# Splitting the eight gelu chunks of the feed-forward into four and four instead of six and two

## The chip, the cores and the metric

The kernel runs on one core of one Trainium2 chip. The time is the device time of one launch in microseconds (us); a profile of one launch lies beside it. In the rows and in the text PE is TensorE, DVE is VectorE, ACT is ScalarE, POOL is GpSimd and SP is the queue that issues most of the transfers.

## The reference

One layer of an audio encoder over 16 sequences. Each has 375 frames of 256 features, of which 369 positions remain after the first stage. All arrays are float32.

```
h  = concat(x[:, o:o+369] for o in (0, 3, 6)) @ tokW.T + tokb
n  = layernorm(h)
gate, u = split(n @ Wi.T)                      # 384 channels each
u  = causal depthwise convolution(u), 4 taps
forget, inp = split(u @ Wg.T + bg)
alpha = exp(-8 softplus(base) sigmoid(forget)); beta = sqrt(1 - alpha^2 + 1e-6)
state[t] = alpha[t] state[t-1] + beta[t] sigmoid(inp[t]) u[t]
h  = h + (gelu(gate) * state) @ Wo.T
n  = layernorm(h)
g  = gelu(n @ binarized(w1).T + b1)            # 1024 features
out = h + g @ binarized(w2).T + b2
```

binarized(w) is the sign of w times the mean of |w| over a row.

## The kernel before

**Layout.** A sequence is worked on with its 369 positions either along the free dimension (features on 128 partitions, in chunks of 128) or as three tiles of 123 positions on partitions. The 1024 features of the feed-forward are eight chunks of 128, so `g` is 128 x 8 x 369.

**Two-part numbers.** TensorE multiplies in a reduced float32 format (`fp32r`). Each operand is therefore held as a high part (a rounded copy, made by ScalarE) and a low part (the operand less its high part, made by VectorE), and products are summed over the pairs of parts. For the feed-forward's second product these are `g_h` and `g_l`. The binarized weights are signs (`w_sign` in the rows), which need one part only.

**The pipeline.** There is no scheduler: each engine has one program written out by hand, and they meet in counting semaphores. The 16 sequences are staggered, so that step `i` of the loop holds the recurrence of sequence `i`, the feed-forward of sequence `i-1` and the first stages of sequence `i+1`. TensorE's order in a step is: `C_forget` and `C_input` (the two halves of u @ Wg, 54 matmuls), transposes of sequence `i-1`, `A` (the first product, sequence `i+1`), `E` of part 0 (gelu chunks 0 and up, four matmuls a chunk), the transposes of `xn1` of sequence `i+1`, `E` of part 1, `B` (n @ Wi), `D` (@ Wo, three tiles of nine matmuls), `F` (@ w2).

**The parts.** `PART` names which gelu chunks form part 0 and part 1. It sets four things in steps 1 to 14: where the transposes stand inside `E`; how many chunks `ffn_hi` (L510, ScalarE) and `ffn_low` (L775, VectorE) do in each of their two instructions; how `ffn_gelu` divides its chunks; and where `F` waits. `F` has its wait for the low part of a part (`g_lo`) inside the loop over the parts:

```
for k, (a, b) in enumerate(parts(n)):
    pe.wait_ge(g_lo, 2 * n + k + 1)
    for t in (0, 2):
        split_product(ffn_tile(n, t), ffn_pairs(t, a, b), a == 0, b == KF)
split_product(ffn_tile(n, 1), ffn_pairs(1, 0, KF)).then_inc(ffn_done, 1)
```

Tiles 0 and 2 of positions are done with part 0, then with part 1; tile 1 follows with all eight chunks. A chunk is two matmuls per tile (`g_h` and `g_l`).

**ScalarE's order** in the second half of a step: eight gelus, `y_h` (L523), `g_h` of part 0 (L510), one gate gelu (L443, waits until `B` has ended), three last taps of the convolution (L435), two gate gelus, `g_h` of part 1 (L510), `x_h` (L409), three `u_h` (L450). **VectorE's order**: `y_l` (L765), `g_l` of part 0 (L775), three taps (L710), `g_l` of part 1 (L775), six taps (L710), three `u_l` (L730), for which the next `C_forget` waits. Earlier in the step VectorE makes `xn1` of the next sequence (L689), on which the transposes (L1018) wait, each tile by itself.

Every matmul of `split_product` has line L960. The last two sequences (14 and 15) use `LAST_PART`, which has four parts of two chunks.

Of the kernel before, what the change touches and what calls it, by code (L numbers as in the profile page):

```python
# [43 lines left out]
KH = HID // P  # L44
FF = 1024
KF = FF // P
PART = ((0, 6), (6, 8))
LAST_PART = ((0, 2), (2, 4), (4, 6), (6, 8))
TAPS = 4
NJ = len(SHIFTS) * KX  # L50
# [33 lines left out]
def need(eng, sem, value):  # L84

    if isinstance(value, int) and value <= 0:
        return
    eng.wait_ge(sem, value)


def parts(n):

    return LAST_PART if at(n, NSEQ - 2) or at(n, NSEQ - 1) else PART

# [11 lines left out]
def e_banks(n):  # L106

    return BANK_E_NEXT_LAST if at(n, NSEQ - 2) else BANK_E_LAST if at(n, NSEQ - 1) else BANK_E


def at(i, k):

    return isinstance(i, int) and i == k


def tower(nc, xT, wtokT, wiT, wgT, woT, w1T, w2T, params, rows, out):
    with ExitStack() as ctx:
# [119 lines left out]
        def exists(i):  # L237

            return not isinstance(i, int) or 0 <= i < NSEQ
# [143 lines left out]
        def _(act):  # L383
# [36 lines left out]
            def xa_parts(n, banks):  # L420
                for c in range(KX):

                    act.wait_ge(t1_done, 2 * n + c + 1)
                    if c == 0:
                        need(act, gi_done, 6 * n)
                    act.activation(xa_h[:, c, 0:T], ps[:, banks[c], 0:T], ACT.Copy).then_inc(xa_hi, 1)

            def last_tap(n, chunks=range(KH)):

                for c in chunks:  # L430
                    act.wait_ge(gi_done, 6 * n + c + 1)
                    if c == 0:
                        need(act, v_ready, n)
                        need(act, u_lo, 3 * n)
                    act.activation(uc[:, c], ps[:, BANK_U[c], 0:T], ACT.Identity,  # L435
                                   scale=par[:, S_CONVW + TAPS * c + 3:S_CONVW + TAPS * c + 4],
                                   bias=par[:, S_CONVB + c:S_CONVB + c + 1]).then_inc(tap0_ready, 1)

            def gate_gelu(n, p, chunks=GATE_ORDER):
                act.wait_ge(gi_done, 6 * n + 2 * KH)  # L440
                need(act, y_ready, n - 1)
                for c in chunks:
                    act.activation(gate[:, p, c], ps[:, BANK_GATE[c], 0:T], ACT.Gelu).then_inc(gate_ready, 1)  # L443
# [8 lines left out]
            def gates_tanh(n, ms=range(2 * KH)):  # L452

                for m in ms:
                    act.wait_ge(fg_done, 6 * n + m + 1)
                    if m == 0:
                        need(act, scanned, 3 * n)
                    if m == KH:
                        need(act, y_lo, n)
                    dst = decay[:, m] if m < KH else state[:, m - KH]  # L460
                    act.activation(dst, ps[:, fg_banks(n)[m], 0:T], ACT.Tanh, scale=0.5,  # L461
                                   bias=half_bg[:, m:m + 1]).then_inc(tanh_ready, 1)

            def xb_parts(n, banks=BANK_T2):
                for c in range(KX):

                    act.wait_ge(t2_done, 2 * n + c + 1)
                    if c == 0:
                        need(act, ff1_done, 8 * n)
                    act.activation(xb_h[:, c, 0:T], ps[:, banks[c], 0:T], ACT.Copy).then_inc(xb_hi, 1)  # L470

            def decays(n):

                act.preload_act_table_set("natural_log_exp_and_others")
                for c in range(KH):
                    if at(n, 0):
                        last_tap(1, [c])
                    act.wait_ge(tanh_ready, 6 * n + c + 1)
                    act.activation(decay[:, c], decay[:, c], ACT.Exp, scale=decay_c[:, c:c + 1],
                                   bias=decay_c[:, c:c + 1]).then_inc(decay_ready, 1)  # L480
                if at(n, 0):
                    u_parts(1, range(0, 2))
                if at(n, NSEQ - 1):
                    xb_parts(n - 1)
                else:
                    act.wait_ge(decay_ready, 3 * n + 3)
                    need(act, xt_ready, n)
                    act.activation(beta[:, :, :], decay[:, :, :], ACT.Square).then_inc(sq_ready, 1)
                if at(n, 0):
                    u_parts(1, range(2, 3))  # L490
                act.wait_ge(sq_ready, n + 1)
                act.activation(beta[:, :, :], beta[:, :, :], ACT.Ln, scale=-0.25,
                               bias=ln_bias[:, 0:1]).then_inc(ln_ready, 1)
                act.wait_ge(ln_ready, n + 1)
                act.activation(beta[:, :, :], beta[:, :, :], ACT.Exp, scale=0.5).then_inc(beta_ready, 1)

            def ffn_gelu(n, half, chunks=None):
                for c in chunks or range(*parts(n)[half]):
                    act.wait_ge(ff1_done, 8 * n + c + 1)
                    if c == parts(n)[half][0]:  # L500

                        need(act, g_lo, 2 * n + 2 if at(n, NSEQ - 1) else 2 * n if at(n, NSEQ - 2) else 2 * n - 1 + half)
                    act.activation(g[:, c], ps[:, e_banks(n)[c], 0:T], ACT.Gelu, scale=alpha1[:, c:c + 1],  # L503
                                   bias=par[:, S_B1 + c:S_B1 + c + 1]).then_inc(g_ready, 1)

            def ffn_hi(n, half):
                a, b = parts(n)[half]
                act.wait_ge(g_ready, 8 * n + b)
                need(act, ffn_done, n)
                act.activation(g_h[:, a:b], g[:, a:b],  # L510
                               ACT.Copy).then_inc(g_hi, 1)
# [8 lines left out]
            def y_part(n):  # L520
                act.wait_ge(y_ready, n + 1)
                need(act, att_done, 3 * n)
                act.activation(y_h[:, :, :], state[:, :, :], ACT.Copy).then_inc(y_hi, 1)  # L523
# [10 lines left out]
            def first(i, p):  # L534

                gates_tanh(0, range(KH))
                xa_parts(1, BANK_T1_SECOND)
                gates_tanh(0, range(KH, 2 * KH))
                act.wait_ge(sp_step, SP_STEPS)
                decays(0)  # L540
                gate_gelu(1, 1)
                y_part(0)
                x_part(2, 0)

            def last(i, p):

                n = NSEQ - 1
                gates_tanh(n, range(KH))
                decays(n)
                act.preload_act_table_set("gelu_and_others")  # L550
                gates_tanh(n, range(KH, 2 * KH))
                ffn_gelu(n - 1, 0)
                ffn_hi(n - 1, 0)
                ffn_gelu(n - 1, 1, [2])
                y_part_chunk(n, 0)
                ffn_gelu(n - 1, 1, [3])
                y_part_chunk(n, 1)
                ffn_hi(n - 1, 1)
                y_part_chunk(n, 2)
                for part in (2, 3):  # L560
                    ffn_gelu(n - 1, part)
                    ffn_hi(n - 1, part)

            def body(i, p):
                if at(i, 0):
                    return first(i, p)
                if at(i, NSEQ - 1):
                    return last(i, p)
                gates_tanh(i)
                if at(i, 1):  # L570
                    decays(i)
                    xb_parts(i - 1)
                    act.wait_ge(w_lo, 3)
                    act.wait_ge(alpha_ready, 1)
                else:
                    xb_parts(i - 1)
                    decays(i)
                ffn_gelu(i - 1, 0, range(0, 3))
                xa_parts(i + 1, BANK_T1)
                ffn_gelu(i - 1, 0, range(3, 6))  # L580
                ffn_gelu(i - 1, 1)
                y_part(i)
                ffn_hi(i - 1, 0)
                gate_gelu(i + 1, 1 - p, GATE_ORDER[:1])
                last_tap(i + 1)
                gate_gelu(i + 1, 1 - p, GATE_ORDER[1:])
                ffn_hi(i - 1, 1)
                if exists(i + 2):
                    x_part(i + 2, p)
                u_parts(i + 1)  # L590

            steps(body)
            n = NSEQ - 1
            xb_parts(n, BANK_T2_LAST)
# [703 lines left out]
```

## Time and profile before

| | us |
|---|---|
| median of 3 runs | 640.25 (639.33 to 640.63) |
| profiled execution, its own time | 637.32 |
| its span, first to last instruction | 635.1 |
| PE busy in the span | 615.8 (97%) |
| DVE busy | 479.2 (75%) |
| ACT busy | 434.4 (68%) |
| POOL busy | 143.6 (23%) |

The profiled execution is 2.9 us under the median and its span leaves out 2.2 us around the instructions. Matmul records overlap: a 128x370 matmul shows 0.33 us while the next starts 0.17 us later, so PE's rate is read from starts and its idle time from the waits.

### The profile page before, as it was taken

The page shows a single profiled execution, that of the slowest core. Times are in us where ns is not written, and L with a number is a line of the kernel's source. Part 1 is how long each engine was busy: PE and PEld are TensorE (multiplying, and loading weights), DVE is VectorE, ACT ScalarE, POOL GpSimd, SP SyncE. Part 2 cuts the span into 40 slices and gives each one's busy share as a digit, 9 for nine tenths or more (in the row PEclk, how much of TensorE's full clock was granted, in tenths as well). Part 3 has the DMA queues.
Part 4 walks back from the last instruction along what each step waited for, and adds up shares of the span by engine and source line. Part 5 has one row for each costly group of instructions (what it writes and reads, how often), then busy time and mean ns, then how long its engine had stood idle before and what let it go on. Part 6 is the DMA issues. An engine that isn't in the chain of part 4 may idle for free.

```text
span 635.1 us, 10959 instructions
## 1 busy us (share of the span) xinstructions
PE 615.8 (97%) x4288; PEld 610.4 (96%) x4288; DVE 479.2 (75%) x1074; ACT 434.4 (68%) x639; POOL 143.6 (23%) x145
## 2 busy tenths in 40 slices
PE   8799999999999999999999999999999999999885
PEld 8798899999999999999999999999999999999785
DVE  6947786887858678785877868587786868788774
ACT  5577875949678594866849586694958769395843
POOL 4330313031131303213030221304013130400230
PEclk9989999999999999999999999999999999999989
DMA  8300001001010000101000010100101010000001
GB/s 306 140 1 2 1 0 32 19 1 50 2 50 1 28 22 2 49 1 47 4 21 28 1 50 1 43 7 6 44 1 48 2 39 11 2 24 1 24 1 48
DMA packets 9608, 18.39 MB, mean 29 GB/s; under 512 B 582, under 2 KB 6486, under 8 KB 9174
## 3 DMA queue, kind: packets, MB, share of 16 engines
q1 hardware_dynamic: 9270, 17.43, 8.2%
q8 instruction: 33, 0.54, 0.3%
q10 hardware_dynamic: 288, 0.28, 0.2%
q14 instruction: 17, 0.14, 0.1%
HBM read 11.67 MB, written 6.05 MB: 28 GB/s over the span
## 4 chain that ended last, share of the span: by engine, by line
PE 84%; issue 7%; DVE 5%; POOL 1%; ACT 1%; DMA 1%; POOLq 0%; DVEq 0%; ACTq 0%
PE ps L960 81%; PE ps L1018 3%; DVE uc L710 1%; DVE xn L689 1%; DMA par<-params 1%; POOL rstd L313 0%; DVE sp L620 0%; POOL outb L348 0%; DVE wg_l L799 0%; DVE state L755 0%; POOL outb L326 0%; DVE state L761 0%; DVE state L748 0%; DVE y_l L765 0%; DVE state L735 0%
## 5 line engine op out<-in xcount | busy, mean ns | idle before, releaser
L960 PE MATMUL ps<-u_h,wg_h 128*128 128x370 f32 x288 | 97.3, 338 | 5.8 <-DVE u_l L730 5.8
L960 PE MATMUL ps<-u_h,wg_l 128*128 128x370 f32 x288 | 97.2, 337 | 0.0
L960 PE MATMUL ps<-u_l,wg_h 128*128 128x370 f32 x288 | 96.0, 333 | 0.0
L960 PE MATMUL ps<-w_sign,g_h 128*123 128x256 f32 x384 | 89.6, 283 | 0.0
L960 PE MATMUL ps<-w_sign,g_l 128*123 128x256 f32 x384 | 89.3, 282 | 0.0
L960 PE MATMUL ps<-xb_h,w_sign 128*128 128x370 f32 x256 | 86.8, 339 | 2.0 <-DVE xb_l L741 1.9
L313 POOL TENSOR_TENSOR rstd<-var_eps,mhalf 123x3 f32<-123x3 f32 (+2 forms) x46 | 36.4, 792 | 230.0 <-DVE var_eps L681 230.0
L960 PE MATMUL ps<-xb_l,w_sign 128*128 128x370 f32 x256 | 85.0, 332 | 0.0
L710 DVE SCALAR_TENSOR_TENSOR uc<-ps,par,uc 128x368 f32<-128x368 f32 (+2 forms) x144 | 77.0, 594 | 1.2 <-ACT uc L435 0.8
L308 POOL TENSOR_TENSOR x_l<-x_raw,x_h 128x750 fp32r<-128x750 f32 x15 | 30.5, 2034 | 206.1 <-ACT x_h L409 206.1
L960 PE MATMUL ps<-tok_wh,x_h 128*123 128x256 f32 x270 | 75.5, 285 | 0.7 <-ACT tok_wh L393 0.7
L503 ACT ACTIVATE g<-ps,par,alpha 128x369 f32<-128x369 f32 x128 | 74.3, 668 | 2.4 <-PE ps L960 2.2
L960 PE MATMUL ps<-tok_wh,x_l 128*123 128x256 f32 x270 | 74.4, 281 | 0.0
L960 PE MATMUL ps<-tok_wl,x_h 128*123 128x256 f32 x270 | 74.3, 280 | 0.0
L960 PEld LDWEIGHTS ps<-w_sign,g_l 128*123 128x123 f32 x384 | 69.4, 184 | 0.0
L960 PEld LDWEIGHTS ps<-w_sign,g_h 128*123 128x123 f32 x384 | 69.3, 184 | 0.0
L461 ACT ACTIVATE decay<-ps,half_bg 128x369 f32<-128x369 f32 x48 | 26.9, 569 | 54.3 <-PE ps L960 54.3
L960 PE MATMUL ps<-xa_h,wi_h 128*128 128x370 f32 x192 | 63.8, 332 | 0.0
L960 PE MATMUL ps<-xa_h,wi_l 128*128 128x370 f32 x192 | 63.8, 332 | 0.0
L960 PE MATMUL ps<-xa_l,wi_h 128*128 128x370 f32 x192 | 63.6, 331 | 0.0
L775 DVE TENSOR_TENSOR g_l<-g,g_h 128x738 fp32r<-128x738 f32 (+1 forms) x36 | 54.7, 1523 | 11.0 <-ACT g_h L510 10.8
L960 PEld LDWEIGHTS ps<-u_h,wg_h 128*128 128x128 f32 x288 | 54.7, 190 | 6.7 <-issue 4.9
(127 smaller groups left out, 1567.0 us busy)
## 6 DMA issues: line engine op xcount, KB each, us to landing
x_raw<-xT SPq DMA_DIRECT2D x16, 375.0 KB, 9.2
out<-outb SPq DMA_DIRECT2D x15, 369.0 KB
g<-wgT SPq DMA_DIRECT2D x1, 1152.0 KB, 10.9
stage_a<-w1T SPq DMA_DIRECT2D x1, 1024.0 KB, 5.8
stage_b<-w2T SPq DMA_DIRECT2D x1, 1024.0 KB, 4.7
stage_a<-wtokT SPq DMA_DIRECT2D x2, 384.0 KB, 6.4
stage_b<-wiT SPq DMA_DIRECT2D x1, 768.0 KB, 8.5
g<-woT SPq DMA_DIRECT2D x1, 384.0 KB, 3.0
```

Source lines behind the costliest of these rows:

```text
L308: pool.tensor_tensor(lo, x_raw[:, p], raw(hi), ALU.subtract).then_inc(x_split, 1)
L313: pool.tensor_tensor(rstd[which][0:TT, tiles], var_eps[which][0:TT, tiles], mhalf[0:TT, tiles], ALU.pow).then_inc(rstd_ready[which], 1)
L461: act.activation(dst, ps[:, fg_banks(n)[m], 0:T], ACT.Tanh, scale=0.5, bias=half_bg[:, m:m + 1]).then_inc(tanh_ready, 1)
L503: act.activation(g[:, c], ps[:, e_banks(n)[c], 0:T], ACT.Gelu, scale=alpha1[:, c:c + 1], bias=par[:, S_B1 + c:S_B1 + c + 1]).then_inc(g_re ...
L689: dve.tensor_scalar(xn[0:TT, t], h[0:TT, p, t], mean[which][0:TT, t:t + 1], rstd[which][0:TT, t:t + 1], ALU.subtract, ALU.mult).then_inc(r ...
L710: dve.scalar_tensor_tensor(out=uc[:, c, d:T], in0=ps[:, BANK_U[c], 0:T - d], scalar=par[:, w:w + 1], in1=uc[:, c, d:T], op0=ALU.mult, op1= ...
L775: dve.tensor_tensor(g_l[:, a:b], g[:, a:b], raw(g_h[:, a:b]), ALU.subtract).then_inc(g_lo, 1)
L960: ins = pe.matmul(acc, a, b, start=(first and k == 0), stop=(last and k == len(pairs) - 1))
L1018: ins = pe.transpose(ps[:, banks[c], t * TT:(t + 1) * TT], xn[0:TT, t, c * P:(c + 1) * P], ident[0:TT, 0:TT])
```

## The change

The two parts become chunks 0 to 3 and 4 to 7. The call in ScalarE's step that did the rest of part 0 after `xa_parts` is shortened to match, so that ScalarE's gelus keep their order.

```
-PART = ((0, 6), (6, 8))
+PART = ((0, 4), (4, 8))
 ...
                 ffn_gelu(i - 1, 0, range(0, 3))
                 xa_parts(i + 1, BANK_T1)
-                ffn_gelu(i - 1, 0, range(3, 6))
+                ffn_gelu(i - 1, 0, range(3, 4))
                 ffn_gelu(i - 1, 1)
```

VectorE, from the gating product of a step to the low part of u; before:

```order
L761 TENSOR_TENSOR state<-state,gate 128x1107
L765 TENSOR_TENSOR y_l<-state,y_h 128x1107
L775 TENSOR_TENSOR g_l<-g,g_h 128x2214
L710 SCALAR_TENSOR_TENSOR uc<-ps,par,uc 128x368 x3
L775 TENSOR_TENSOR g_l<-g,g_h 128x738
L710 SCALAR_TENSOR_TENSOR uc<-ps,par,uc 128x367 x3
L710 SCALAR_TENSOR_TENSOR uc<-ps,par,uc 128x366 x3
L730 TENSOR_TENSOR u_l<-uc,u_h 128x369 x3
```

The same place of the changed kernel:

```order
L761 TENSOR_TENSOR state<-state,gate 128x1107
L765 TENSOR_TENSOR y_l<-state,y_h 128x1107
L775 TENSOR_TENSOR g_l<-g,g_h 128x1476
L710 SCALAR_TENSOR_TENSOR uc<-ps,par,uc 128x368 x3
L775 TENSOR_TENSOR g_l<-g,g_h 128x1476
L710 SCALAR_TENSOR_TENSOR uc<-ps,par,uc 128x367 x3
L710 SCALAR_TENSOR_TENSOR uc<-ps,par,uc 128x366 x3
L730 TENSOR_TENSOR u_l<-uc,u_h 128x369 x3
```

No instruction moves on VectorE; two chunks' worth of elements go from the first `g_l` to the second. ScalarE's two `g_h` (L510) change in the same way.

TensorE inside `F`, where a piece of the difference shows the first group of matmuls of tiles 0 and 2 (part 0) and the wait for part 1:

```order
 L960 MATMUL ps<-w_sign,g_h 123x256
 L960 MATMUL ps<-w_sign,g_l 123x256
-L960 MATMUL ps<-w_sign,g_h 123x256
-L960 MATMUL ps<-w_sign,g_l 123x256
-L960 MATMUL ps<-w_sign,g_h 123x256
-L960 MATMUL ps<-w_sign,g_l 123x256
-L960 MATMUL ps<-w_sign,g_h 123x256
-L960 MATMUL ps<-w_sign,g_l 123x256
-L960 MATMUL ps<-w_sign,g_h 123x256
-L960 MATMUL ps<-w_sign,g_l 123x256
 L960 MATMUL ps<-w_sign,g_h 123x256 [waits g_lo]
 L960 MATMUL ps<-w_sign,g_l 123x256
```

Eight matmuls fewer stand ahead of the wait for part 1: it is on the 17th matmul of `F` instead of the 25th. The eight come back behind it.

TensorE inside `E`, the transposes of `xn1` at their new place:

```order
 L960 MATMUL ps<-xb_h,w_sign 128x370
 L960 MATMUL ps<-xb_l,w_sign 128x370
+L1018 MATMUL ps<-ident,xn 128x123 [waits xn1_ready]
+L1018 MATMUL ps<-ident,xn 128x123
+L1018 MATMUL ps<-ident,xn 128x123 [waits xn1_ready]
+L1018 MATMUL ps<-ident,xn 128x123
+L1018 MATMUL ps<-ident,xn 128x123 [waits xn1_ready]
+L1018 MATMUL ps<-ident,xn 128x123
 L960 MATMUL ps<-xb_h,w_sign 128x370
 L960 MATMUL ps<-xb_l,w_sign 128x370
```

They stood eight `E` matmuls (two chunks) further down.

## Rows read from the trace of the kernel before

**Rows 1.** The profile's page: the span, and TensorE's busy time and instruction count.
```profile
span 635.1 us, 10959 instructions
PE 615.8 (97%) x4288; PEld 610.4 (96%) x4288; DVE 479.2 (75%) x1074; ACT 434.4 (68%) x639; POOL 143.6 (23%) x145
```

**Rows 2.** Windows: start:end, length, busy us per engine (instructions), PEclk, DMA share, GB/s.
```profile
76.00:593.00 517.00, 516.67 (x3628) 514.90 (x3626) 399.78 (x907) 362.11 (x539) 112.90 (x111) 1.00 0.06 20
```

**Rows 3.** Timeline, step 7: start, length, engine, line. B's last matmul, then ScalarE.
```profile
312.02 0.33 PE L960 MATMUL ps<-xa_l,wi_h 128*128 128x370 f32 x1
...
310.38 2.05 ACT L510 ACTIVATE g_h<-g 128x2214 fp32r<-128x2214 f32 x1
312.39 0.48 ACT L443 ACTIVATE gate<-ps 128x369 f32<-128x369 f32 x1
...
314.39 0.86 ACT L443 ACTIVATE gate<-ps 128x369 f32<-128x369 f32 x2
315.11 0.85 ACT L510 ACTIVATE g_h<-g 128x738 fp32r<-128x738 f32 x1
```

**Rows 4.** Timeline of VectorE in the same step.
```profile
312.46 2.47 DVE L775 TENSOR_TENSOR g_l<-g,g_h 128x2214 fp32r<-128x2214 f32 x1 [0.64 <-ACT g_h L510]
...
316.37 0.92 DVE L775 TENSOR_TENSOR g_l<-g,g_h 128x738 fp32r<-128x738 f32 x1
317.20 3.13 DVE L710 SCALAR_TENSOR_TENSOR uc<-ps,par,uc 128x367 f32<-128x367 f32 x6
320.25 1.44 DVE L730 TENSOR_TENSOR u_l<-uc,u_h 128x369 fp32r<-128x369 f32 x3
```

**Rows 5.** Timeline of TensorE: matmuls 1, 17 and 25 of F, first of C_forget.
```profile
315.38 0.30 PE L960 MATMUL ps<-w_sign,g_h 128*123 128x256 f32 x1
...
317.28 0.28 PE L960 MATMUL ps<-w_sign,g_h 128*123 128x256 f32 x1
...
318.23 0.28 PE L960 MATMUL ps<-w_sign,g_h 128*123 128x256 f32 x1
...
321.08 0.33 PE L960 MATMUL ps<-u_h,wg_h 128*128 128x370 f32 x1
```

**Rows 6.** Groups by shape: count | busy us, mean ns | idle before.
```profile
L775 DVE TENSOR_TENSOR g_l<-g,g_h 128x2214 fp32r<-128x2214 f32 x14 | 34.5, 2468 | 8.9 <-ACT g_h L510 8.9
L510 ACT ACTIVATE g_h<-g 128x2214 fp32r<-128x2214 f32 x14 | 28.6, 2046 | 0.0
L775 DVE TENSOR_TENSOR g_l<-g,g_h 128x738 fp32r<-128x738 f32 x22 | 20.2, 922 | 2.0 <-ACT g_h L510 1.8
L510 ACT ACTIVATE g_h<-g 128x738 fp32r<-128x738 f32 x20 | 16.9, 844 | 0.2
```

**Rows 7.** Timeline, last step: VectorE releases TensorE, which had been waiting.
```profile
603.42 0.52 DVE L868 TENSOR_TENSOR y_l<-state,y_h 128x369 fp32r<-128x369 f32 x1
604.00 0.38 PE L960 MATMUL ps<-wo_h,y_h 128*123 128x256 f32 x1 [1.69 <-DVE y_l L868]
604.22 0.28 PE L960 MATMUL ps<-wo_l,y_h 128*123 128x256 f32 x1
```

**Rows 8.** Timeline, xn1 and its transposes: step 7, then step 1.
```profile
301.79 1.27 DVE L689 TENSOR_SCALAR xn<-h,mean,rstd 123x256 f32<-123x256 f32 x3
304.08 0.80 PE L1018 MATMUL ps<-ident,xn 123*128 123x123 f32 x6
...
78.19 1.06 DVE L689 TENSOR_SCALAR xn<-h,mean,rstd 123x256 f32<-123x256 f32 x3 [0.16 <-POOL rstd L313]
79.81 0.79 PE L1018 MATMUL ps<-ident,xn 123*128 123x123 f32 x6
```

**Rows 9.** A wait of step 1, and windows (columns as in rows 2).
```profile
75.61 0.41 PE L960 MATMUL ps<-xb_h,w_sign 128*128 128x370 f32 x1 [1.13 <-DVE xb_l L741]
...
74.00:77.00 3.00, 1.87 (x13) 1.58 (x12) 2.69 (x10) 1.18 (x3) 0.00 (x0) 1.00 0.00 0
606.00:614.00 8.00, 7.38 (x50) 7.17 (x48) 4.38 (x15) 2.78 (x5) 1.47 (x1) 0.79 0.01 2
```

## The prediction

> **What bounds the kernel now.** I read the page first. TensorE is busy for 615.8 of 635.1 us, the next engine for 479.2 [rows 1]. A busy share alone doesn't prove a bound, so I then asked for the windows: from 76 to 593 us TensorE is busy for 516.67 of 517.00 us, with a granted clock of 1.00 [rows 2]. So from the middle of step 1 to the end of step 14 TensorE waits for nobody. All its idle time lies in the start and in the last step, which this change doesn't reach. Two things follow. The change keeps every matmul, so it can't win time there: there is nothing to win but 0.33 us. And any wait that it opens on TensorE is paid in full, once a step, since no idle time behind it takes it up. The question is therefore how much cover each of TensorE's waits has, and I read that from the timelines of one step. Step 7 stands for all: the wide low part comes 14 times, mean 2468 ns, with an idle sum of 8.9 us before it, 0.64 each [rows 4, 6].
>
> **The part of a step that matters.** Start from the end of `B`. Its last matmul starts at 312.02 and ends at 312.35; ScalarE's first gate gelu, which waits for it, starts at 312.39 [rows 3]. Behind that gelu stand three taps and two gelus, and then the high part of part 1 at 315.11, 2.72 us later. It ends at 315.96. VectorE does the low part of part 1 from 316.37 to 317.29, when its three taps are done, then six taps from 317.20 and the low part of u from 320.25 [rows 4]. TensorE runs `D` and begins `F` at 315.38. Its 17th matmul starts at 317.28 and its 25th, which today waits for that low part, at 318.23; `C_forget` begins at 321.08 [rows 5]. So today's wait has 0.94 us of cover (317.29 against 318.23).
>
> **Edit 1, wider copies for part 1.** At 1476 elements the trace has no instruction, but it has the same two at 738 and at 2214, and 1476 is the middle. ScalarE: (844 + 2046) / 2 = 1445 ns. VectorE: (922 + 2468) / 2 = 1695 ns [rows 6]. The bounds are the narrow rows from below and the wide ones from above; I take the middle, since length grows with width and 1476 lies halfway. The Trainium skill's page "VectorE: DVE Perf Modes", in its section on the TRN2 errata, gives VectorE's SBUF cost as 58 + FD / Accel cycles at 0.96 GHz, beside a warning that it comes out short; by it this instruction would last an estimated 1.60 us, and the added time would be 1.4 us smaller in all. It gives 2.37 us for the wide instruction where the row has 2.47, so I go by the rows.
>
> **Where its end falls.** ScalarE can't begin earlier: the first high part is 0.60 us shorter (2046 - 1445), but the gate gelu behind it waits for `B`, which ends when it did. That 0.60 becomes idle time of ScalarE. So the second high part still starts at 315.11 and ends at 315.11 + 1.45 = 316.56. VectorE followed such an end by 0.03 us (310.38 + 2.05 = 312.43, start 312.46 [rows 3, 4]), and it is free: its first low part now runs from about 311.86 to 313.56 and its three taps, each released by one of ScalarE's taps, which all lie ahead of its two gelus at 314.39 [rows 3], end near 315.2. The second low part runs from 316.59 to 318.29.
>
> **Edit 2, the wait in F comes sooner.** The wait for part 1 is now on the 17th matmul, which TensorE would start at 317.28 [rows 5]. The data come at 318.29. For a TensorE released by VectorE I read rows 7: the low part ends at 603.42 + 0.52 = 603.94, the first matmul starts at 604.00, and the next at 604.22 instead of 0.12 later. So work resumes as if it had started at 604.10, 0.16 after the data. The wait costs 318.29 + 0.16 - 317.28 = 1.17 us. It has two halves, and both edits are needed for it: the later data (1.00 us) and the earlier need (0.95) against a cover of 0.94. In 14 steps: 14 x 1.17 = 16.4 us. Its own bounds are 1.0 and 1.35 a step (a copy a tenth shorter or longer, a restart of 0.06 to 0.25).
>
> **What is late next.** Behind the second low part VectorE's six taps and the low part of u come 1.00 us later (318.29 against 317.29). Their first piece, about a third of 1.44 us, ended near 320.75, so now near 321.75; `C_forget` now begins at 321.08 + 1.17 = 322.25. Covered, by more than before, so nothing is added. Behind the waiting matmul on TensorE stand the rest of `F` and all of the next step; this is why the wait isn't given back. On ScalarE `x_h` comes 0.6 us later, with POOL's low part and a load behind it, which are needed a step later. At the loop's next turn the chain starts again from the end of `B`, which moves with TensorE, so the same wait comes again, neither growing nor shrinking.
>
> **Edit 3, the transposes two chunks earlier.** Eight `E` matmuls at 0.17 us are 1.36 us, so the transposes would start at 304.08 - 1.36 = 302.72 [rows 8]. VectorE finishes the third tile of `xn1` at 301.79 + 1.27 = 303.06, and this chain hangs on the end of `A`, which doesn't move. The first two tiles are there in time; the pair for the third tile stands about half of the 0.80 us behind the first, near 303.14, with its weight load ahead of it, so with 0.06 to 0.16 for the release it waits for 0 to 0.2 us. I take 0.1, for 13 steps 1.3 us. In step 1 the tiles come later against the transposes (end 79.25, transposes at 79.81 - 1.36 = 78.45): 0.4 us. ScalarE's earlier `xa_h` gains nothing, since VectorE takes it up behind its scan anyway. Everything before `B` adds to the wait in `F`, as that one is counted from the end of `B`. Together 1.7 us, between 0 and 4.
>
> **The sum.** 16.4 + 1.7 = 18.1 us. On the profiled execution 637.3 + 18.1 = 655.4. The median lies 2.9 us above that execution, so for the median 640.25 + 18.1 = 658.4 us, 2.8% slower.
>
> **The rivals.**
> *The clock falls too (chance 0.05).* In the last step TensorE waits 1.69 us and shortly again, and from 606 to 614 the granted clock is 0.79 [rows 7, 9]: a stretch at 1.2 instead of 2.4 GHz that costs 8 x 0.21 = 1.7 us. If every new wait brought that, 14 x 1.7 = 24 us would come on top: 682 us. Against it: the wait of 1.13 us in step 1 left the clock at 1.00 [rows 9], and mine is of that length with dense work on both sides. The Trainium skill's page "TensorE: Matmul & The Clock Gate", section "The HAM clock gate", has the rule behind this: full clock is granted for activity and is taken back after idleness. By that rule a longer wait is the likelier to cost clock, and the trace has the drop behind the longer ones only.
>
> *ScalarE doesn't hang on B (0.06).* If the gate gelu waits for the copy ahead of it, and not for `B`, then ScalarE's row moves up by 0.60 us, the wait in `F` is 0.57 and the sum 14 x 0.57 + 1.7 = 9.7: 650 us. For it: copy and gelu adjoin (312.43 and 312.39). Against it: 312.39 is also just 0.04 behind the end of `B`, and the program has that wait.
>
> *A second wait behind the first (0.05).* If the low part of u is later than I think, or `xn1`'s third tile is, by 0.3 to 0.6 us a step, 4 to 8 us come on top: 662 to 667 us.
>
> *No slower (0.03).* If the length of the copies were a price per instruction, ScalarE's would end at 315.96, VectorE's would run from there for 0.92 and end at 316.9, and 317.07 is before 317.28. Only the transposes' 0 to 1.7 us would be left: 640 to 642 us. It decides at 317.12: both copies together would have to take 2.0 us after 315.11 instead of 3.17. The two widths in rows 6 (922 and 2468 ns) speak against it. The Trainium skill's page "VectorE: DVE Perf Modes", in the section named above, has a fixed cost per instruction that weighs less the larger the operand; a split into equal halves changes nothing in the count, and here it would buy nothing.
>
> **How the numbers follow.** My forecast has 0.81. Its own range, from 14 to 22 us added (F 1.0 to 1.35 a step, transposes 0 to 4), is 654 to 662. The range given is 652.5 to 664, into which parts of the second-wait case fall. A change of 0.2% (1.3 us) is about what a measurement of this kernel can tell. Only the "no slower" case can end within it: same 0.03, faster 0.01, slower 0.96.
>
> **What would show it.** In the profile after: 14 idle times of TensorE before an L960 matmul of `w_sign,g_h`, released by VectorE's `g_l` L775, each about 0.9 to 1.0 us (the page counts from the matmul's modelled end, 0.16 us after the next could start); `g_l` and `g_h` at 1476 wide with 1.70 and 1.45 us; ScalarE idle for about 0.5 us before the gate gelu; small or no waits of L1018 for `xn`, one of about 0.4 at 78 us; no wait for `u_l` from 76 us on; a clock of 1.00 there; steps of 38.6 instead of 37.3 us. I am wrong if the waits sit at `u_l` or `xn` instead, if their sum is far from 18 us, or if the clock shows dips.

## The result and the profile after

The changed kernel took 656.52 us (median of 4 runs, 652.96 to 660.36) against 639.89 us: ratio 1.0261, 95% interval 1.02 to 1.0322. Measured again later it took 656.28 against 639.63 us, ratio 1.0278 (1.025 to 1.0307). The forecast was 658.4 us in a range of 652.5 to 664. The profiled execution took 653.91 us, its span 652.1, which is 17.0 us more than in [rows 1].

First the page's busy line and the window that answers to [rows 2]. Both show the same matmuls, and a gap where there was none: 535.00 - 521.27 = 13.7 us without a busy TensorE from 76 us to the start of the last step's waits, at full clock.

```profile
span 652.1 us, 10959 instructions
PE 619.5 (95%) x4288; PEld 610.5 (94%) x4288; DVE 481.4 (74%) x1074; ACT 433.8 (67%) x639; POOL 148.9 (23%) x145
...
76.00:611.00 535.00, 521.27 (x3628) 515.91 (x3628) 402.90 (x908) 361.88 (x541) 118.00 (x111) 1.00 0.07 19
```

The waits of the whole span name the gap (who waited for whom: us in total, times, longest).

```profile
PE ps L960 <- DVE g_l L775: 12.6, 14, 0.9
...
ACT gate L443 <- PE ps L960: 10.1, 14, 0.7
...
PE ps L960 <- DVE u_l L730: 5.8, 3, 4.6
```

Fourteen waits for `g_l`, one a step, and ScalarE's new idle time before the gate gelu, also 14 times. The three waits for `u_l` are those of the start, as before; none was added.

The timeline of step 7, the answer to [rows 3 to 5]: ScalarE, VectorE, then TensorE's matmuls 1, 16 and 17 of `F`, the one behind it, and the first of `C_forget`.

```profile
319.00 1.43 ACT L510 ACTIVATE g_h<-g 128x1476 fp32r<-128x1476 f32 x1
321.05 0.48 ACT L443 ACTIVATE gate<-ps 128x369 f32<-128x369 f32 x1 [0.62 <-PE ps L960]
...
323.77 1.47 ACT L510 ACTIVATE g_h<-g 128x1476 fp32r<-128x1476 f32 x1
...
320.46 1.70 DVE L775 TENSOR_TENSOR g_l<-g,g_h 128x1476 fp32r<-128x1476 f32 x1
...
325.28 1.70 DVE L775 TENSOR_TENSOR g_l<-g,g_h 128x1476 fp32r<-128x1476 f32 x1 [1.46 <-ACT g_h L510]
326.89 3.13 DVE L710 SCALAR_TENSOR_TENSOR uc<-ps,par,uc 128x367 f32<-128x367 f32 x6
329.94 1.44 DVE L730 TENSOR_TENSOR u_l<-uc,u_h 128x369 fp32r<-128x369 f32 x3
...
324.05 0.31 PE L960 MATMUL ps<-w_sign,g_h 128*123 128x256 f32 x1
...
325.86 0.28 PE L960 MATMUL ps<-w_sign,g_l 128*123 128x256 f32 x1
...
327.03 0.38 PE L960 MATMUL ps<-w_sign,g_h 128*123 128x256 f32 x1 [0.90 <-DVE g_l L775]
327.25 0.28 PE L960 MATMUL ps<-w_sign,g_l 128*123 128x256 f32 x1
...
330.93 0.33 PE L960 MATMUL ps<-u_h,wg_h 128*128 128x370 f32 x1
```

`[0.90 <-DVE g_l L775]` is the idle time before a row and the engine, tile and line that ended it. Read from the gate gelu on: 2.72 us to the second `g_h`, as before; that one's end (325.24) releases VectorE at 325.28; the low part ends at 326.98; TensorE restarts at 327.03. The 17th matmul would have started at 325.98, 0.12 behind the 16th; work resumes as if at 327.13 (327.25 less 0.12): 1.15 us lost. From the start of `F` to `C_forget` it is 6.88 us against 5.70 [rows 5]: 1.18 us.

The two copies, the answer to [rows 6]:

```profile
L775 DVE TENSOR_TENSOR g_l<-g,g_h 128x1476 fp32r<-128x1476 f32 x28 | 47.5, 1697 | 20.7 <-ACT g_h L510 20.5
L510 ACT ACTIVATE g_h<-g 128x1476 fp32r<-128x1476 f32 x28 | 40.6, 1450 | 0.0
```

And the transposes of `xn1` with VectorE's `xn` ahead of them, the answer to [rows 8], here of step 8: six in 0.82 instead of 0.80 us, with no idle time recorded.

```profile
348.95 1.27 DVE L689 TENSOR_SCALAR xn<-h,mean,rstd 123x256 f32<-123x256 f32 x3
349.89 0.82 PE L1018 MATMUL ps<-ident,xn 123*128 123x123 f32 x6
```

The chain of work that ended last (shares of the span by engine) has let ScalarE and VectorE in:

```profile
PE 72%; DVE 9%; ACT 8%; issue 8%; POOL 1%; DMA 1%; ACTq 0%; POOLq 0%; DVEq 0%
```

It was 84% TensorE and 1% ScalarE before. The link that was added is the one in the timeline: end of `B`, gate gelu, taps, high part, low part, `F`.

**Steps as a measure.** The first gate gelu of a step starts at 88.41 in step 1 and at 573.72 us in step 14 before, at 89.91 and 590.69 after. Over 13 steps that is 37.33 and 38.52 us a step. In these two profiles this length repeats within 0.04 us, while launches of one kernel lie up to 8.5 us apart (636.0 to 644.5 us for the kernel before in the later measurements). The experiments are therefore read by the step first.

### The profile page after: what moved, and what is told of

It is laid out like the page before. It is cut to its first block, busy times and chain, and to the rows that moved or that the text cites. A ratio compares the mean times of both kernels' runs of the same rounds, so it can differ in the third digit from the quotient of the medians.

```text
span 652.1 us, 10959 instructions
## 1 busy us (share of the span) xinstructions
PE 619.5 (95%) x4288; PEld 610.5 (94%) x4288; DVE 481.4 (74%) x1074; ACT 433.8 (67%) x639; POOL 148.9 (23%) x145
## 4 chain that ended last, share of the span: by engine, by line
PE 72%; DVE 9%; ACT 8%; issue 8%; POOL 1%; DMA 1%; ACTq 0%; POOLq 0%; DVEq 0%
PE ps L960 69%; DVE g_l L775 3%; ACT uc L435 3%; PE ps L1018 3%; ACT g_h L510 3%; ACT gate L443 2%; DVE uc L710 1%; DVE xn L689 1%; POOL rstd L313 1%; DMA par<-params 1%; DVE sp L620 0%; DVE wg_l L799 0%; POOL outb L348 0%; DVE state L755 0%; POOL outb L326 0%
## 5 line engine op out<-in xcount | busy, mean ns | idle before, releaser
L960 PE MATMUL ps<-w_sign,g_h 128*123 128x256 f32 x384 | 91.6, 286 | 12.6 <-DVE g_l L775 12.6
L308 POOL TENSOR_TENSOR x_l<-x_raw,x_h 128x750 fp32r<-128x750 f32 x15 | 35.7, 2383 | 215.9 <-ACT x_h L409 215.9
L960 PEld LDWEIGHTS ps<-w_sign,g_h 128*123 128x123 f32 x384 | 69.1, 184 | 15.5 <-DVE g_l L775 15.5
L775 DVE TENSOR_TENSOR g_l<-g,g_h 128x1476 fp32r<-128x1476 f32 (+1 forms) x36 | 54.9, 1526 | 22.7 <-ACT g_h L510 22.3
```

Source lines behind the costliest of these rows:

```text
L308: pool.tensor_tensor(lo, x_raw[:, p], raw(hi), ALU.subtract).then_inc(x_split, 1)
L775: dve.tensor_tensor(g_l[:, a:b], g[:, a:b], raw(g_h[:, a:b]), ALU.subtract).then_inc(g_lo, 1)
L960: ins = pe.matmul(acc, a, b, start=(first and k == 0), stop=(last and k == len(pairs) - 1))
```

## The experiments

Each was measured beside the kernel before, on the same chip as it.

| kernel | step, us | time, us (before) | ratio, interval |
|---|---|---|---|
| before | 37.33 | | |
| changed | 38.52 | 656.52 (639.89) | 1.0261 (1.02 to 1.0322) |
| changed, again | 38.52 | 656.28 (639.63) | 1.0278 (1.025 to 1.0307) |
| transposes only | 37.36 | 640.69 (639.98) | 1.0017 (0.9986 to 1.0047) |
| parts without transposes | 38.50 | 655.99 (639.98) | 1.0245 (1.0187 to 1.0302) |
| early wait only | 37.48 | 640.48 (639.98) | 1.001 (0.9976 to 1.0043) |
| five and three | 37.52 | 641.68 (639.98) | 1.0014 (0.9979 to 1.0048) |
| wait filled | 38.52 | 655.74 (640.1) | 1.0242 (1.0193 to 1.0291) |
| low part in two | 39.76 | 671.28 (640.1) | 1.0468 (1.0427 to 1.0509) |
| three and five | 40.37 or 41.87 | 688.57 (640.1) | 1.0747 (1.0695 to 1.0798) |
| both copies in two | 37.69 | 643.4 (640.1) | 1.0054 (1.002 to 1.0088) |
| low in two, x later | 38.31 | 651.81 (639.63) | 1.0204 (1.0171 to 1.0237) |

**1. Transposes only.** `E` is divided behind chunk 3, everything else is as before.

```
             def E(n, half):
-                for c in range(*parts(n)[half]):
+                e_parts = parts(n) if at(n, NSEQ - 2) or at(n, NSEQ - 1) else ((0, 4), (4, 8))
+                for c in range(*e_parts[half]):
```

> Only the transposes stand two chunks earlier in E; gelus, copies and F stay as in the kernel before (six and two). Theory (the whole loss is the wait in F): within 0.5 us of before, from 0.02 us a step for the transposes and 0.3 us once in step 1. Rival (the earlier transposes wait for xn1 and cost 0.1 to 0.3 us a step): 1.5 to 4 us slower.

The step grew by 0.02 us and the time can't be told from no change. The transposes' new place is as good as free; the rival of 0.1 to 0.3 us a step is out.

**2. Parts without transposes.** The opposite cut: the changed kernel with `((0, 6), (6, 8))` in that line of `E`.

> The changed kernel with the transposes back at their old place behind chunk 5; copies, gelus and F are four and four. Theory: the wait in F stays at 1.17 us a step, so 16 us slower than before, 14 rows of TensorE waiting 0.90 us for g_l. Rival (transposes and F share the loss): 12 to 15 us slower.

The step is 38.50 us, and its waits from 90 to 610 us are one line, the same as in the changed kernel:

```profile
PE ps L960 <- DVE g_l L775: 12.6, 14, 0.9
```

So the loss belongs to the copies and to `F`: 1.17 us a step. Experiments 1 and 2 together give 0.02 + 1.17 = 1.19 us, the whole difference.

**3. Early wait only.** The kernel before, with `F` alone divided four and four; its data are still six and two.

```
             def F(n):
 ...
-                for k, (a, b) in enumerate(parts(n)):
+                for k, (a, b) in enumerate(((0, 4), (4, 8))):
                     pe.wait_ge(g_lo, 2 * n + k + 1)
```

> Copies as before (six and two), but F has its second wait already on its 17th matmul, as in the changed kernel. This is the half of the change that brings the need forward by 0.95 us, against a cover of 0.94. Theory: the data, with 0.16 us for the restart, come 0.17 us late, 14 x 0.17 = 2.4 us slower (between 0.5 and 3). Rival (the place of the wait is what costs, whatever the copies): 16 us slower.

The step is 37.48 us, 0.15 more; 14 of these are 2.0 us against 2.4 expected. The wait is too short to be counted as idle, but it shows in the starts of matmuls 16 to 18 of `F`:

```profile
133.24 0.28 PE L960 MATMUL ps<-w_sign,g_l 128*123 128x256 f32 x1
133.38 0.38 PE L960 MATMUL ps<-w_sign,g_h 128*123 128x256 f32 x1
133.60 0.28 PE L960 MATMUL ps<-w_sign,g_l 128*123 128x256 f32 x1
```

0.36 us where two matmuls take 0.24. Asking 0.95 us earlier uses up the cover and costs 0.15 us, the restart; the later data on top of it cost 1.0 us more. That is the sum of the prediction, measured by halves.

**4. Five and three.** `PART = ((0, 5), (5, 8))`, and `range(3, 5)` in ScalarE's call.

> Five and three chunks. Theory: the second high part ends at 316.24, the low part (1.31 us) at 317.58 in the clock of step 7, and the 21st matmul wants it at 317.75: no wait or one of 0.0 to 0.1 us a step, 0 to 1.5 us slower than before. Rival (cost goes linearly with the chunks moved, half of them here): 8 us slower.

Not linear, so that rival is out, but the step grew by 0.19 us where I had allowed 0.1. `F` doesn't wait. The time is lost one place on, at `C_forget`:

```profile
96.57 1.44 DVE L730 TENSOR_TENSOR u_l<-uc,u_h 128x369 fp32r<-128x369 f32 x3
...
96.98 0.28 PE L960 MATMUL ps<-w_sign,g_l 128*123 128x256 f32 x1
97.16 0.43 PE L960 MATMUL ps<-u_h,wg_h 128*128 128x370 f32 x1
97.43 0.33 PE L960 MATMUL ps<-u_h,wg_l 128*128 128x370 f32 x1
```

The first `u_l`, a third of that row, ends near 97.1 and `C_forget` could have begun at 97.10. It starts at 97.16, and its second matmul 0.27 us later instead of 0.17: the mark of a restart, 0.16 us of the 0.19. I had worked out only the wait in `F` here. For the changed kernel I had worked out both, and there `F`'s wait is the longer and covers the one at `u_l`.

**5. The wait filled.** Before the real product of tile 2 with part 0 stands the same product once more, for nothing; the output is unchanged.

```
                     for t in (0, 2):
+                        if k == 0 and t == 2:
+                            split_product(ffn_tile(n, t), ffn_pairs(t, a, b), True, True)
                         split_product(ffn_tile(n, t), ffn_pairs(t, a, b), a == 0, b == KF)
```

> The changed kernel with eight more matmuls in F, ahead of the wait for part 1: tile 2's product with part 0 is done twice, the first time for nothing (the second starts its sum anew). They last 8 x 0.118 = 0.94 us, where TensorE now waits 1.17. Theory: they fit into the wait, the step stays at 38.52 us and the time is that of the changed kernel. Rival (F's matmuls themselves set the step): a step of 39.5 us and 13 us more.

The step stayed at 38.52 us with 112 matmuls more. So the step is set by the chain through ScalarE and VectorE, not by TensorE's work. It also gives the size of the hole: 0.94 us fit into it, and the matmul behind the wait still shows a restart (0.22 us to the next instead of 0.12).

**6. The low part in two.** An attempt to shorten the wait: VectorE's second low part in two instructions, `F` in three groups of chunks.

```
+                if b - a == 4 and half == 1:
+                    dve.tensor_tensor(g_l[:, 4:6], g[:, 4:6], raw(g_h[:, 4:6]), ALU.subtract).then_inc(g_lo_mid, 1)
+                    a = 6
                 dve.tensor_tensor(g_l[:, a:b], ...).then_inc(g_lo, 1)
 ...
-                for k, (a, b) in enumerate(parts(n)):
-                    pe.wait_ge(g_lo, 2 * n + k + 1)
+                for k, (a, b) in enumerate(((0, 4), (4, 6), (6, 8))):
+                    if k == 1:
+                        pe.wait_ge(g_lo_mid, n + 1)
+                    else:
+                        pe.wait_ge(g_lo, 2 * n + (1 if k == 0 else 2))
```

> The changed kernel with VectorE's low part of part 1 made by two instructions of two chunks each, and F waiting for each pair of chunks. The first pair is ready at 317.51 in the clock of step 7, so F waits only 0.39 us. Theory, with the next wait in line: the low part of u still comes 1.07 us later (a second instruction costs 0.07), first piece 321.82, and C_forget would start at 321.47, so it waits some 0.5 us: a step of 38.2 us, 12 to 13 us slower than before. Rival (only the wait in F counts): a step of 37.75 us, 6 us slower.

Theory and rival were both wrong: steps of 39.61 and 39.90 us in turn, slower than the changed kernel. VectorE and POOL in one step:

```profile
334.03 0.93 DVE L777 TENSOR_TENSOR g_l<-g,g_h 128x738 fp32r<-128x738 f32 x1 [1.46 <-ACT g_h L511]
334.87 2.24 DVE L779 TENSOR_TENSOR g_l<-g,g_h 128x738 fp32r<-128x738 f32 x1
...
334.78 1.54 POOL L309 TENSOR_TENSOR x_l<-x_raw,x_h 128x750 fp32r<-128x750 f32 x1 [14.78 <-ACT x_h L410]
```

The second of two like instructions takes 2.24 us instead of 0.93. It starts 0.09 us behind POOL's `x_l`, which ends at 336.32; from there it is 0.79 us to its end. It looks as if VectorE stood still until POOL was through, which experiment 7 tests. In the changed kernel the order is the other way round: VectorE's single wide instruction is under way (325.28 to 326.98) when POOL's begins, and POOL's is the stretched one:

```profile
326.04 2.31 POOL L308 TENSOR_TENSOR x_l<-x_raw,x_h 128x750 fp32r<-128x750 f32 x1 [14.79 <-ACT x_h L409]
```

The Trainium skill's page "SBUF — State Buffer", section "Who interferes with whom", says that a VectorE instruction with two SBUF inputs and a GpSimd instruction that reads SBUF exclude each other; its section "SBUF: two separate sides" adds that whichever starts first keeps the shared ports for its whole length. These rows agree, in both directions.

**7. Low part in two, x later.** The test of that: experiment 6 with ScalarE's `x_part` behind `u_parts`, which moves POOL's `x_l` behind VectorE's `u_l`.

> As the kernel with VectorE's low part in two, whose second pair of chunks lasted 2.24 us instead of 0.92 because it began 0.09 us behind POOL's x_l (1.54 us). Here ScalarE's x_h comes behind the three u_h, so that POOL's x_l falls behind VectorE's u_l. Theory (VectorE's two-input instruction stood still until POOL's was through): the second pair lasts 0.92 us again, F waits 0.4 and C_forget 0.4 to 0.5 us, a step of 38.2 us, 13 us slower than before. Rival (the second instruction is slow by itself): the step stays at 39.75 us, 31 us slower.

```profile
322.62 0.93 DVE L777 TENSOR_TENSOR g_l<-g,g_h 128x738 fp32r<-128x738 f32 x1 [1.46 <-ACT g_h L511]
323.46 0.92 DVE L779 TENSOR_TENSOR g_l<-g,g_h 128x738 fp32r<-128x738 f32 x1
...
328.77 1.51 POOL L309 TENSOR_TENSOR x_l<-x_raw,x_h 128x750 fp32r<-128x750 f32 x1 [20.19 <-ACT x_h L410]
...
323.19 0.28 PE L964 MATMUL ps<-w_sign,g_l 128*123 128x256 f32 x1
323.60 0.38 PE L964 MATMUL ps<-w_sign,g_h 128*123 128x256 f32 x1
...
327.93 0.44 PE L964 MATMUL ps<-u_h,wg_h 128*128 128x370 f32 x1 [0.27 <-DVE u_l L731]
```

The instruction is back at 0.92 us and the step at 38.31, 1.4 us shorter, by an edit that only shifts ScalarE's `x_h` and POOL's `x_l` in time. ScalarE's copy isn't the cause: in the changed kernel it runs beside VectorE's wide instruction (325.10 to 325.96), which takes its normal 1.70 us. The exclusion is shown. The four profiles with an overlap also give its size. The instruction that came second lasted longer by the time that the other still had to run, less 0.13 to 0.14 us: 1.32 of 1.45 us in experiment 6, 0.80 of 0.94 in the changed kernel, 0.39 of 0.53 in the kernel before (where `x_l` took 1.90 us), 0.16 of 0.29 in experiment 8 below.

The wait that comes next in line is shown too: `F` is down to a short wait (0.41 us from the 16th to the 17th matmul instead of 0.12), and `C_forget` now waits for `u_l`. Only 0.21 of the 1.19 us came back.

**8. Both copies in two.** As experiment 6, with ScalarE's second high part in two as well, so that VectorE starts 0.6 us earlier.

> As the kernel with the low part in two, and ScalarE's high part of part 1 in two instructions as well, so that VectorE's first pair of chunks follows the first one. The first pair is then ready at 316.91 and the second at 317.75, both ahead of F. Left is the low part of u, 0.47 us later than in the kernel before: its first piece, with 0.16 us to restart, at 321.4 against 321.08. Theory: no wait in F, 0.2 to 0.35 us at u, a step of 37.5 to 37.7 us, 3 to 5 us slower than before. Rival (the split itself is harmless once F doesn't wait): a step of 37.35 us.

The step is 37.69 us, 0.36 more than before, and 643.4 us is 3.3 more: as expected. Here the first low part starts early enough to keep VectorE ahead of POOL (324.48 against 325.11):

```profile
322.75 0.86 ACT L512 ACTIVATE g_h<-g 128x738 fp32r<-128x738 f32 x1
...
323.64 0.93 DVE L781 TENSOR_TENSOR g_l<-g,g_h 128x738 fp32r<-128x738 f32 x1 [0.84 <-ACT g_h L512]
324.48 0.92 DVE L784 TENSOR_TENSOR g_l<-g,g_h 128x738 fp32r<-128x738 f32 x1
...
325.11 1.67 POOL L309 TENSOR_TENSOR x_l<-x_raw,x_h 128x750 fp32r<-128x750 f32 x1 [14.88 <-ACT x_h L410]
...
328.62 0.28 PE L969 MATMUL ps<-w_sign,g_l 128*123 128x256 f32 x1
328.95 0.44 PE L969 MATMUL ps<-u_h,wg_h 128*128 128x370 f32 x1
```

`F` has no wait left. What is left is at `C_forget`, 0.33 us behind the last matmul of `F` instead of 0.11 in the kernel before, since `u_l` starts 8.34 us after the gate gelu instead of 7.86. This is the best four-four found, and still behind six-two.

**9. Three and five.** `PART = ((0, 3), (3, 8))`, without ScalarE's second call.

> Three and five chunks. Theory: high part of part 1 ends at 316.86, its low part (2.08 us) at 318.97, the 13th matmul wants it at 316.81: a wait of 2.3 us in F; the transposes stand another 0.68 us earlier and wait 0.6 to 0.7 us. Step 40.2 to 40.4 us, 41 to 44 us slower than before if the clock holds. With waits of 2.3 us I also expect stretches at 1.2 GHz in some steps, which would add up to 1.7 us each.

Of the 13 steps nine are 40.35 to 40.40 us, inside the estimate, and four are 41.8 to 41.9. Windows in a stretch at full clock and behind one wait (columns as in [rows 2]), then the first matmuls after that wait:

```profile
76.00:130.00 54.00, 51.05 (x342) 49.60 (x341) 40.23 (x92) 35.80 (x53) 10.08 (x10) 1.00 0.05 15
217.40:220.80 3.40, 3.40 (x18) 3.40 (x17) 3.40 (x8) 1.46 (x3) 1.28 (x1) 0.50 0.02 5
...
217.07 0.38 PE L959 MATMUL ps<-w_sign,g_h 128*123 128x256 f32 x1 [2.07 <-DVE g_l L774]
...
217.64 0.42 PE L959 MATMUL ps<-w_sign,g_l 128*123 128x256 f32 x1
217.85 0.42 PE L959 MATMUL ps<-w_sign,g_h 128*123 128x256 f32 x1
```

Behind five of the 14 waits of 2.07 us the granted clock fell to 1.2 GHz (matmuls 0.21 us apart instead of 0.12), for 1.5 us a time; the fifth is behind the last wait, after the 13 steps. What decides behind which ones it falls isn't shown.

**10. The changed kernel again.**

> The changed kernel itself, timed in five more rounds to narrow the ratio and to see the wait in a second profile. Theory: 14 waits of 0.90 us in F, a step of 38.52 us, 16 to 18 us slower than before, with launches 7 us apart that differ in the clock of the first 80 us and not in the steps.

Same 14 waits, same step. Of six launches five took 655.9 to 656.9 us and one 661.0. Its profiled launch was 3.0 us longer than the first one's, and the two profiles say where: the first step's gate gelu is 1.28 us later, with a stretch at 1.2 GHz some 20 us before it,

```profile
66.02:69.43 3.41, 3.41 (x19) 3.41 (x18) 1.97 (x3) 3.38 (x6) 0.61 (x1) 0.50 0.00 0
76.00:600.00 524.00, 510.27 (x3563) 505.25 (x3562) 393.66 (x886) 355.10 (x530) 113.12 (x106) 1.00 0.07 19
```

and the last step has another such stretch that the first profile lacks. I had put all of the scatter into the first 80 us; the last step has its share. The stretch at 66 us also shows that a long wait isn't needed for one: the waits of TensorE in the 20 us before it are 0.76, 0.42 and 0.24 us, and the first profile has the same three and no such stretch.

## Why the prediction was right

**What bounds it.** Right. TensorE's window without a gap [rows 2] meant that every new wait is paid in full. Step 14 still shows the same wait as step 1.

**Edit 1, the length of the copies.** Worked out as 1445 and 1695 ns, measured 1450 and 1697. The cost on the Trainium skill's page "VectorE: DVE Perf Modes" (its section on the TRN2 errata), an estimated 1.60 us, is short of the measured 1.70, as the prediction took it to be.

**Where its end falls.** Right, including ScalarE's idle time before the gate gelu: 0.62 us, with 2.72 us from there to the second high part. The rival in which ScalarE doesn't hang on `B` needed this to be zero.

**Edit 2, the wait in `F`.** Predicted 1.17 us a step; 1.15 by the restart, 1.17 by the step of experiment 2. Its two halves were measured: 0.15 with the early wait alone, 1.0 more with the later data.

**What is late next.** Right for this kernel, no wait at `u_l` was added. Experiments 4, 7 and 8 show that it stands close behind: when the wait in `F` shrinks, `u_l` holds what remains.

**Edit 3, the transposes.** This is the term that was mis-sized. I took 0.1 us a step and 0.4 once, 1.7 us in all. Measured were 0.02 us a step (experiment 1) and about 0.2 us in step 1 (12.99 us from the start of `E` to the gate gelu in experiment 1, 12.80 before), 0.5 us in all. The third tile arrives nearly as it is asked for.

**The sum.** 18.1 us predicted. The spans differ by 17.0: step 1's gate gelu is 1.50 us later, 13 steps of 1.19 make 15.5, and from step 14's gate gelu to the end it is 61.41 us against 61.38. Not all of this is the change. Of the 1.50 us, 0.2 are the transposes. The other 1.3 are there at 51 us already, before anything that the change touches, behind a stretch at 1.2 GHz that lasts until 39 us instead of 37. In the last stretch the 14th wait makes `D` start 1.2 us later, and 0.4 us more pass behind the last matmul, a part that lies between 6.8 and 7.5 us in the profiles; against them stands a stretch at 1.2 GHz that the profile before had at 606 us [rows 9] and this one hasn't, worth about 1.6 us. So the change itself costs 0.2 + 15.5 + 1.2 = 16.9 us, which is the prediction less the 1.2 us that it had too much for the transposes. That the spans come to 17.0 as well is luck: what belongs to the single launches happens to cancel. The medians differ by 16.6 us.

**The clock.** Its rival didn't come: in the two profiles of the changed kernel the granted clock is 1.00 through all 14 steps. Experiment 9 shows that the mechanism is real, with waits of 2.07 us instead of 0.90, and that 1.7 us was a fair price for it (1.5 measured). The argument that only longer waits are followed by a drop was weaker than it looked: the 1.69 us wait of the last step [rows 7] stands in the first profile of the changed kernel too (1.68 us), without a drop, and in the second one with it (at 626 us), and that second profile has the stretch at 66 us behind waits of 0.76 us and less.

**No slower.** Out by the copies' lengths.

## What to carry to other kernels

When one engine has no idle time in the loop, price an edit by the cover of its waits, not by work: here nothing was added or removed, and 2.6% went because one wait was asked for 0.95 us earlier and answered 1.0 us later against a cover of 0.94. An equal division isn't a neutral choice where a pipeline stage consumes parts one after another; here the last part should be small, as its copies lie in full ahead of the consumer (steps of 37.33, 37.52, 38.52 and 40.37 us for two, three, four and five chunks in it). And a second wait may stand 0.3 us behind the first: work out both before shortening one.

## What the runs showed of the hardware

VectorE's two-input instruction of 128 x 738 took 2.24 us instead of 0.92 when it started 0.09 us behind a POOL instruction reading SBUF, and 0.92 again when POOL's work was moved; when VectorE was first, POOL's took 2.31 us instead of the 1.51 of experiment 7. TensorE's granted clock was 1.00 through all 28 waits of 0.90 us in the two profiles of the changed kernel and fell behind 5 of 14 waits of 2.07 us, at 1.5 us each. A restart after a wait cost 0.05 us from the data's end to the first matmul and 0.10 us more before the second.
